# Down weights and eight expert tiles requested inside the last batch, and the odd value buffer cleared on GpSimd

**Profile.** The page is one execution under the profiler, slowest core; times in us unless marked ns, Lnnn a source line. Parts: engine busy times, 40 slices in busy tenths (PEclk is TensorE's granted clock), DMA queues, the critical chain, the costliest instruction groups (busy, mean ns, idle before and its releaser), DMA issues.

```text
span 898.9 us, 18420 instructions
## 1 busy us (share of the span) xinstructions
PE 820.2 (91%) x5632; PEld 376.6 (42%) x5633; DVE 633.4 (70%) x2252; ACT 667.7 (74%) x1092; POOL 223.4 (25%) x297
## 2 busy tenths in 40 slices
PE   3499999999999999999999999999999749899994
PEld 1223344343434344434343434344343326566663
DVE  8655969696868677786868696969684318767763
ACT  1298978888888888888879797988889615456652
POOL 2000121212122130303031212131202204556654
PEclk9699999999999999999999999999999959999998
DMA  2993010102011010202020202020101273455551
GB/s 67 307 322 99 1 67 1 66 2 66 10 57 36 31 54 14 67 1 66 2 67 1 66 1 67 1 66 2 48 2 49 75 230 96 131 159 148 153 144 48
DMA packets 47681, 65.04 MB, mean 72 GB/s; under 512 B 5230, under 2 KB 39175, under 8 KB 47568
## 3 DMA queue, kind: packets, MB, share of 16 engines
q1 hardware_dynamic: 40736, 46.32, 18.7%
q0 software_dynamic: 6656, 16.93, 5.1%
q10 hardware_dynamic: 176, 0.40, 0.1%
HBM read 40.11 MB, written 24.56 MB: 72 GB/s over the span
## 4 chain that ended last, share of the span: by engine, by line
PE 74%; DVE 14%; issue 5%; ACT 3%; DMA 3%; SPq 0%; POOL 0%; DVEq 0%; POOLq 0%; ACTq 0%
PE pv L1370 21%; PE sc L1359 13%; PE sc L1556 7%; PE ps_a L1304 5%; DVE down_words L805 4%; PE ps_c L1440 4%; PE sc L1572 3%; PE ps_a L1431 3%; PE ps_a L1320 3%; PE ps_a L1432 2%; ACT arena L584 2%; DMA down_words<-in_L_ffn_routed_down_w 2%; PE ps_c L1404 2%; PE pv L1565 2%; PE pv L1378 2%
## 5 line engine op out<-in xcount | busy, mean ns | idle before, releaser
L584 ACT ACTIVATE arena<-sc 128x1024 f32<-128x1024 f32 x512 | 508.7, 1029 | 102.7 <-PE sc L1359 102.4
L1370 PE MATMUL pv<-arena,vx_odd 128*32 128x512 f32 x1024 | 137.2, 608 | 18.8 <-DMA down_words<-in_L_ffn_routed_down_w 18.8
L1370 PE MATMUL pv<-arena,down_words 128*32 128x512 f32 x1024 | 137.2, 608 | 0.0
L549 POOL DMA_INDIRECT out<-o_tok,m_id x80 | 78.9, 986 | 85.9 <-DVE o_tok L1210 43.6
L1359 PE MATMUL sc<-down_words 32*128 32x512 f16 x512 | 91.7, 386 | 7.6 <-ACT arena L584 6.4
L1359 PE MATMUL sc<-qks_odd 32*128 32x512 f16 x512 | 90.4, 384 | 4.3 <-ACT arena L584 4.2
L1556 PE MATMUL sc<-wgu,qk_sq 128*128 x160 | 83.9, 606 | 2.3 <-DVE qk L1194 1.8
L525 POOL DMA_INDIRECT expert_rows<-rows,place_i x64 | 64.0, 1000 | 69.0 <-DVE rows L947 51.3
L1359 PEld LDWEIGHTS sc<-down_words 32*128 32x128 f16 x512 | 22.8, 91 | 115.0 <-issue 59.2
L656 ACT ACTIVATE qk<-sc 128x256 f32<-128x256 f32 x80 | 30.7, 383 | 52.1 <-PE sc L1556 51.1
L1359 PEld LDWEIGHTS sc<-qks_odd 32*128 32x128 f16 x512 | 22.7, 90 | 106.2 <-issue 55.6
(11 more groups left out here) (259 smaller groups left out, 1396.2 us busy)
## 6 DMA issues: line engine op xcount, KB each, us to landing
more_rows<-expert_rows SPq DMA_DIRECT2D x41, 194.0 KB
expert_rows<-tmp_c SPq DMA_DIRECT2D x2, 3104.0 KB, 20.7
mod_c<-mod_rows SPq DMA_DIRECT2D x16, 256.0 KB
wgu<-in_L_ffn_routed_gate_w SPq DMA_DIRECT2D x1, 4096.0 KB, 23.7
wgu<-in_L_ffn_routed_up_w SPq DMA_DIRECT2D x1, 4096.0 KB, 34.7
z<-expert_rows SPq DMA_DIRECT2D x20, 194.0 KB
z<-in_L_attn_x SPq DMA_DIRECT2D x14, 256.0 KB, 3.6
hT<-expert_rows SPq DMA_DIRECT2D x10, 194.0 KB
```

Source lines behind the costliest of these rows:

```text
L549: pl.indirect_dma_start(out_rows, bass.IndirectOffsetOnAxis(m_id[r][:, :].bitcast(U32), 0), m_y[r % RY], None, bounds_check=TOKENS - 1, oo ...
L584: nc.scalar.activation(probs[s % NP], sc[s % 2][:, :], ACT.Exp, scale=c_reg).then_inc(exp_done, 1)
L1370: last = te.matmul(pv[g // 2][32 * j:32 * j + 32, :], vx[p][:, t, g * HG + j, :], probs[(2 * u + j // 2) % NP][:, j % 2 * N:(j % 2 + 1) * ...
```

**Starting point.**

- median of 3 runs: 899.51 us (898.73 to 901.21)
- profiled execution: its time, its span: 900.65 us, 898.9 us
- TensorE matmul busy: 820.2 us, 91% of the span
- ScalarE busy: 667.7 us, 74%
- VectorE busy: 633.4 us, 70%
- GpSimd busy: 223.4 us, 25%
- mean granted TensorE clock: 0.975

**Reference program.**

```python
def layer(x, Wq, Wk, Wv, Wo, qn_w, kn_w, gate_w, sg_w, su_w, sd_w, rg_w, ru_w, rd_w, c, wmod):
    # x: (16, 512, 128) float32, 16 heads of 8; c: (16, 128); 32 experts with inner size 256
    mod = (silu(c) @ wmod).reshape(16, 6, 1, -1)
    sa, ca, ga, sb, cb, gb = (mod[:, i] for i in range(6))
    ga, gb = (sign(g) * maximum(abs(g), 0.25) for g in (ga, gb))      # sign is +1 at 0
    h = layernorm(x) * (1 + ca) + sa
    q, k, v = rms_norm(h @ Wq.T, qn_w), rms_norm(h @ Wk.T, kn_w), h @ Wv.T   # norms per head
    x = x + ga * (softmax(q @ k.T * 8 ** -0.5) @ v) @ Wo.T
    h = layernorm(x) * (1 + cb) + sb
    shared = (silu(h @ sg_w) * (h @ su_w)) @ sd_w
    logits = h @ gate_w
    e, score = argmax(logits), sigmoid(max(logits))                    # one expert per token
    hs = h * score
    routed = (silu(hs @ rg_w[e]) * (hs @ ru_w[e])) @ rd_w[e]
    return x + gb * (shared + routed)
```

**Change tried.** On SyncE the two requests for down weights, and those for the first eight tiles, move from behind the last batch into its body, ahead of `load_mod_c` of that batch. Their own waits are the same. On TensorE the wait for the down weights moves from ahead of the last value products to the first product that reads them, in `m_downs`, and the waits for the gate weights and for the early tile table move behind the value products. In the head the clear of `vx[1]` and the two writes of ones into it go from VectorE to GpSimd, between the variance steps of batches 0 and 1, with a semaphore of their own (`vx_const`) that VectorE waits for before it first copies values into the buffer.

```diff
--- before.py
+++ after.py
@@ -243,7 +243,7 @@
 
         w_in, c_in, x_first, x_second, x_third, x_more, w_rest, exp_w_in, down_w_in = map(
             sem, ("w_in", "c_in", "x_first", "x_second", "x_third", "x_more", "w_rest", "exp_w_in", "down_w_in"))
-        pool_const, dve_const, pool_start = map(sem, ("pool_const", "dve_const", "pool_start"))
+        pool_const, dve_const, pool_start, vx_const = map(sem, ("pool_const", "dve_const", "pool_start", "vx_const"))
         c_tanh_done, c_silu, cT_ps, cT_sb, mod_ps, mod_first, mod_step, mod_out = map(
             sem, ("c_tanh_done", "c_silu", "cT_ps", "cT_sb", "mod_ps", "mod_first", "mod_step", "mod_out"))
         wT_ps, wT_done, cmax_step = map(sem, ("wT_ps", "wT_done", "cmax_step"))
@@ -410,9 +410,34 @@
                 sp.wait_ge(c_z, b.at(2, 2 - 2 * ZB))
                 sp.dma_start(z[:, z_of(b), :], x[b.add].rearrange("(t p) d -> p t d", p=128)).then_inc(x_more, 16)
 
+            def tile_row(t):
+                k = slice(t.add, t.add + 1) if t.reg is None else bass.ds(t.at(1, 0), 1)
+                return sp.value_load(t_row_i[0:1, k], min_val=0, max_val=ALL_ROWS)
+
+            def load_tile(t, r):
+                at = tile_row(t)
+                need(sp, m_id_ready, t.at(1, 1 - R))
+                need(sp, m_y_sb, t.at(1, 1 - R))
+                sp.dma_start(mx[r], rows_dram[bass.ds(at, 128), :]).then_inc(m_in[r], 16)
+
+            def load_down(lo, hi):
+                sp.dma_start(wd[:, lo:hi, :, :], rd_w[lo:hi].rearrange("e (k p) d -> p e k d", p=128)).then_inc(down_w_in, 16)
+
             def attend(b, p, later, first):
                 if later > 1:
                     load_mod_a(b.plus(2))
+                if b.add == NB - 1:
+                    sp.wait_ge(scores_done, b.at(PAIRS, 1))
+                    sp.wait_ge(pv_done, b.at(QUADS, 0))
+                    sp.wait_ge(c_x1, b.at(1, 0))
+                    load_down(0, E // 2)
+                    load_down(E // 2, E)
+                if b.add == NB - 1:
+                    sp.wait_ge(pad_out, PADS_OUT)
+                    sp.wait_ge(f_step, EARLY_STEPS)
+                    sp.wait_ge(c_scat, 16 * T * EARLY_BATCHES)
+                    for n in range(R):
+                        load_tile(Step(n), n)
                 load_mod_c(b)
                 if not first and b.add + ZB - 1 < NB:
                     load_x(b.plus(ZB - 1))
@@ -422,30 +447,7 @@
             batches(attend)
 
 
-            def load_down(lo, hi):
-                sp.dma_start(wd[:, lo:hi, :, :], rd_w[lo:hi].rearrange("e (k p) d -> p e k d", p=128)).then_inc(down_w_in, 16)
-
-            sp.wait_ge(scores_done, (NB - 1) * PAIRS + 1)
-            sp.wait_ge(pv_done, (NB - 1) * QUADS)
-            sp.wait_ge(c_x1, NB - 1)
-            load_down(0, E // 2)
-            load_down(E // 2, E)
-
-            def tile_row(t):
-                k = slice(t.add, t.add + 1) if t.reg is None else bass.ds(t.at(1, 0), 1)
-                return sp.value_load(t_row_i[0:1, k], min_val=0, max_val=ALL_ROWS)
-
-            sp.wait_ge(pad_out, PADS_OUT)
-            sp.wait_ge(f_step, EARLY_STEPS)
-            sp.wait_ge(c_scat, 16 * T * EARLY_BATCHES)
-
-            def load_tile(t, r):
-                at = tile_row(t)
-                need(sp, m_id_ready, t.at(1, 1 - R))
-                need(sp, m_y_sb, t.at(1, 1 - R))
-                sp.dma_start(mx[r], rows_dram[bass.ds(at, 128), :]).then_inc(m_in[r], 16)
-
-            for n in range(SURE):
+            for n in range(R, SURE):
                 if n == EARLY:
                     sp.wait_ge(t_step, TABLE_STEPS)
                     sp.wait_ge(c_scat, 16 * T * NB)
@@ -526,6 +528,10 @@
                                           rows[:, t, :], None).then_inc(c_scat, 16)
 
             a_rstd_h(Step(0))
+            pl.memset(vx[1][:, :, :, :], 0.0).then_inc(vx_const, 1)
+            pool.wait_ge(vx_const, 1)
+            for odd in range(2):
+                pl.memset(vx_heads(1, slice(None), odd)[:, :, :, :, 2 * DH + odd:2 * DH + odd + 1], 1.0).then_inc(vx_const, 1)
             a_rstd_h(Step(1))
 
             def attend(b, p, later, first):
@@ -701,15 +707,13 @@
 
             v.memset(stack[:, :, :, :, 24:32], 0.0).then_inc(dve_const, 1)
             v.memset(skipped[:, :], 0.0)
+            v.memset(vx[0][:, :, :, :], 0.0).then_inc(dve_const, 1)
             for p in range(2):
-                v.memset(vx[p][:, :, :, :], 0.0).then_inc(dve_const, 1)
                 v.memset(pv[p][:, :], 0.0).then_inc(dve_const, 1)
-            dve.wait_ge(dve_const, 5)
+            dve.wait_ge(dve_const, 4)
             v.memset(stack[:, 1, :, :, 24:26], 1.0).then_inc(dve_const, 1)
-            for p in range(2):
-                for odd in range(2):
-                    v.memset(vx_heads(p, slice(None), odd)[:, :, :, :, 2 * DH + odd:2 * DH + odd + 1], 1.0)\
-                        .then_inc(dve_const, 1)
+            for odd in range(2):
+                v.memset(vx_heads(0, slice(None), odd)[:, :, :, :, 2 * DH + odd:2 * DH + odd + 1], 1.0).then_inc(dve_const, 1)
             dve.wait_ge(pool_const, CONSTANTS)
             v.tensor_copy(ident_h[:, :], ident[:, :]).then_inc(dve_const, 1)
             v.tensor_copy(before[:, :], before_f[:, :]).then_inc(dve_const, 1)
@@ -1070,6 +1074,8 @@
                     normalise(prev, OG - 1)
                 if b.add == NB - 1:
                     early_tiles()
+                if first:
+                    dve.wait_ge(vx_const, 3)
                 if later:
                     a_copy_qkv(nxt, q, 0)
                     a_copy_qkv(nxt, q, 1)
@@ -1281,7 +1287,7 @@
             te.matmul(sc[0][0:NB, 0:4 * D], cT[:, :], wmod_sb[:, 0:4 * D], start=True, stop=True)
             te.matmul(sc[0][0:NB, 4 * D:6 * D], cT[:, :], wmod_sb[:, 4 * D:6 * D], start=True, stop=True).then_inc(mod_ps, 1)
             pe.wait_ge(wT_done, 1)
-            pe.wait_ge(dve_const, 12)
+            pe.wait_ge(dve_const, 9)
             pe.wait_ge(mod_first, 2)
             c_reg = pe.alloc_register("pe_c")
             pe.wait_ge(cmax_step, 4)
@@ -1568,6 +1574,8 @@
             def m_downs(t, r):
                 pe.wait_ge(m_hT_sb, t.at(1, 1))
                 need(pe, m_y_mul, t.at(1, -1))
+                if t.reg is None and t.add == 0:
+                    pe.wait_ge(down_w_in, 32)
                 for k in range(IK):
                     last = te.matmul(m_y_bank[r % 2], m_hT[r % 2][:, k * 128:(k + 1) * 128],
                                      wd[:, expert(r), k, :].rearrange("p o d -> p (o d)"), start=(k == 0), stop=(k == IK - 1))
@@ -1583,10 +1591,9 @@
                     m_downs(t.plus(-3), (r - 3) % R)
                 load_expert(t.plus(1), (r + 1) % R)
 
+            values(b, 1, QUADS - 1)
             pe.wait_ge(exp_w_in, 32)
-            pe.wait_ge(down_w_in, 32)
             pe.wait_ge(f_step, EARLY_STEPS)
-            values(b, 1, QUADS - 1)
             load_expert(Step(0), 0)
             pe.wait_ge(o_norm, OG * (NB - 1) + 1)
             m_transpose_x(Step(0), 0)
```

**Outcome.** Run time went down by 2.4%.

The changed kernel takes 878.44 us (median of 4 runs, 877.36 to 879.63) against 900.36 us (4 runs of the kernel before). The ratio is 0.9758, 95% interval 0.9733 to 0.9782: 2.4% faster. The profiled execution took 877.61 us with a span of 875.9 us, 23.0 us under the span before.

What follows compares the result with a forecast made beforehand. TensorE limits the sixteen batches, but where the change acts it waits 18.77 us for the down weights. Gains 18.0 + 2.9 + 1.8 = 22.7, less 0.7, make 22.0 us: 877.5 us expected, between 873.5 and 882.5.

Steps and rivals of the forecast that it cites:

- The weights requested 30 us sooner or more: End of the batches: the same down-weight bytes are requested early in batch 15, some 30 us sooner or more.
- 18.0 us for the stall: Last value products: they then need only ScalarE's last exponential, done at 713.81 against a start at 731.79; removes 18.0 us.
- 2.9 us for the low clock behind the stall: Last value products to VectorE's copy: 5.9 of 6.5 us, nearly all TensorE's, should halve at full clock; 2.9 us.
- 1.8 us for the head: Head: VectorE carries the chain; moving the odd buffer's clear to GpSimd frees about 2.2 us, counted as 1.8.
- the discount for a lost lead: Head: about 2.2 us is all on the path if the first batch keeps the lead; only 1.8 counted.
- 0.7 us lost to the transfer in batch 15: Last batch: the early transfer disturbs it, taking 0.7 us off the gain.
- Nothing for the first eight tiles: After the batches: the first eight tiles are in place too, but their transfer was hardly waited for; no gain counted.
- The strongest way to the other side: Batch 15: 4 MB transfer delays TensorE by the stall's cost, head gains nothing; 899.5 us or more; same 0.02, slower 0.01.
- a head that gains nothing: Head: no gain from the moved clear, the second condition for 899.5 us or a little more; no chance of its own.

**Why the prediction was right, and which step of it was wrong.**

The forecast was 877.5 us between 873.5 and 882.5, 22.0 us less than before. Measured are 878.44 us and a ratio of 0.9758, which is 21.8 us less than 900.36. The mechanism held, a stall that an earlier request removes. That the total came within a tenth or two is in part luck: by the profiled executions, whose spans differ by 23.0 us, about 1 us more than the medians, one step was 0.5 us too large, two together 1.3 us too small, and one part of the change was priced at nothing that is worth about 5 us.

**The main cause is the time at which the down weights and the first tiles are requested.** Before, both requests stood in SyncE's queue behind a load that waited for batch 14's shared output, and TensorE stood idle 18.77 us at the end of the batches. With both requests inside batch 15, TensorE's waits moved behind the value products, and the clear left on VectorE, the kernel took 880.49 us against 901.2: 20.8 us less, ratio 0.9769 (0.9747 to 0.9792); the move of the waits is worth nothing that shows, as told below. In the whole change the weights go out at 684.58 instead of 712.27 us, are in place at about 703, and the last value products wait 0.85 us, for an exponential.

Step by step:

- **The weights requested 30 us sooner or more: 27.7, and 25.3 without the 2.4 us of the head.** The request waits for batch 14's residual sum, which ends at 684.43 us in the changed kernel. It was early enough, as the weights are in place some 8 us before the last value products.
- **18.0 us for the stall: right, 17.93.** It was read from ScalarE's idle time before its copy (19.97 us) and not from TensorE's wait (18.77 us), because ScalarE's last exponential is what the products need next. That left 0.8 us of the wait standing, and 0.85 us is what it was.
- **2.9 us for the low clock behind the stall: 2.37.** The stretch from the last value products to VectorE's copy fell from 6.46 to 4.09 us. Halving 5.9 us was too much: in the kernel after, the path between the two transposes of the outputs runs through VectorE's reciprocal and its products (0.36 and 0.49 us, the same in both kernels), which TensorE's clock doesn't touch. Half of the remaining 5.0 us would be 2.5.
- **1.8 us for the head: 2.30 at the first norm and 2.37 where batch 15 begins the table of the first tiles; with the clear alone moved, 2.4 us by the ratio 0.9973 (0.996 to 0.9987).** That interval, 1.2 to 3.6 us, doesn't tell 1.8 from 2.3; at the first norm the traces do, and over the batches they agree, 2.3 us between the means of the five profiles with the clear on GpSimd and of the three without. The sum of durations, 1.76 plus 0.42 plus the small writes, was the better estimate, and the discount for a lost lead wasn't needed: VectorE led the chain up to its first norm (12.90 to 10.60 us). GpSimd's 5.22 us of idle time ahead of its first variance step, given as the room for the clear, isn't where it went: it runs behind that step, from 8.26 to 10.06 us.
- **0.7 us lost to the transfer in batch 15: none.** A stretch of batch 15 lasts 30.98 us with the 4 MB in flight and 30.98 us without, the same engines working on it. The Trainium skill, SBUF — State Buffer, section "SBUF: two separate sides", says that engine ports and DMA ports cannot contend with each other. By that rule a transfer takes nothing from TensorE's operands, and this trace agrees, with TensorE busy 10.00 of 10 us while the DMA share is 1.06.
- **Nothing for the first eight tiles: wrong, though the sum hid it.** The step said that their transfer was hardly waited for. In the trace of the kernel before that is so: the first tile's transpose followed the value products at once, at 733.66 us. But those rows had been requested from 720.51 us on and travelled under the stall for the weights. With these eight requests put back and the rest of the change made, TensorE waits 1.73 and 1.32 us for rows, its clock falls again (the gate product 2.01 us for 1.02), and the kernel takes 883.92 us against 901.2, ratio 0.9813 against 0.9758: about 5.0 us of the gain go. The sum came out since it priced the whole stall as gone, and that needs both requests.
- **The move of TensorE's wait was given no price of its own, and none shows.** With the wait back ahead of the value products and all else changed the time is 878.6 us, ratio 0.9757. With the wait moved and nothing else the kernel took 899.82 us against 901.2, ratio 0.9986 (0.9971 to 1.0001), and TensorE waited 18.23 us for the first tile's rows in place of 18.77 us for weights.

The late weights and the late tiles were limits one behind the other. With the tiles early and the weights late the kernel took 890.03 us against 900.64, with a wait of 10.06 us for the weights; that is 11.7 us of span above the whole change. With the weights early and the tiles late it is 4.7 us above. With both late and only the clear moved it is 21.4 us above (spans of 897.3 and 875.9), more than the two together. So neither part's worth can be read from the row that names one releaser.

The strongest way to the other side, a transfer that holds up the last batch as long as the stall had been, is refuted by the same 30.98 us, and a head that gains nothing by the first norm, 2.30 us sooner.

**What to carry to other kernels.**

When a stall on one transfer is to be removed, list all that travels or is requested during it: each will be the next wait once the first is gone, and its idle time in the row before is hidden. Read the gain from the engine that releases the work next (here ScalarE's idle time), and price a request that stands in an in-order queue by what it waits behind, not by its own needs: here the weights' own conditions held some 25 us before they were asked for (the last of them, batch 14's residual sum, ended at 686.8 us, the request went out at 712.27). A wait moved later on the consumer gave nothing that shows here, since the data needed next was queued after the same transfer.

**What the runs showed of the hardware.**

- **A GpSimd clear of SBUF held up a VectorE operation until it ended.** While GpSimd cleared the buffer (8.26 to 10.06 us), VectorE's TENSOR_SCALAR of 128 by 128 took 1.64 us and ended at 10.14; before it took 0.28 us. The Trainium skill, SBUF — State Buffer, section "SBUF: two separate sides", describes a port pair that the two engines share under an exclusive lock: when VectorE's operation runs in a mode that takes both ports, the later of the two waits out the whole instruction. An end 0.08 us after the clear's agrees; in which mode this operation ran, no trace here shows. Not every operation was held up: the reciprocal of one column, begun at 8.30 us inside the clear, took 0.16 us as before. The delay cost nothing, as VectorE would have waited for TensorE's weight transposes: its copy of these starts at 9.90 us after, and at 12.21 before, the same 2.3 us apart as everything else in the head. The clear itself takes 1.80 us on GpSimd and 1.76 us on VectorE.
- **The clock in the head differs between profiles of the same head.** The first two projections took 1.56 us in the changed kernel and 0.91 us with the clear moved alone, though the programs do the same up to there, and the granted clock of the first 20 us was 0.91 and 1.00. It cost 0.8 us by the statistics of batch 1 (1.49 us sooner in place of 2.3). The batches made it up. What decides it stays open.
- **The clock fell after three short waits.** With the tiles late, TensorE idled 0.85, 1.73 and 1.32 us with short work between; the gate product behind the third took 2.01 us, as at 1.2 GHz, against 1.02 us in the changed kernel, and the mean granted clock from 710 to 720 us was 0.76. In the changed kernel only the first of these waits was there, and the clock stayed at 1.00 from 700 to 720 us.
- **A request can hold the queue that issues it for microseconds.** The two requests for the down weights, in rows of 0.5 KB, took SyncE 6.40 us to issue in the changed kernel, and the first four tiles, requested while these were still under way, 10.36 us. With the tiles late and no large transfer ahead of them the four took 4.04 us, and with the tiles early and the weights behind them 3.70 us. What part the small rows have in the 6.40 us no run here separates.
